# Second-layer groups of 16, 24, 16 and 8 tiles, a buffer of its own for the normalised tiles of the LSTM units, and a new common order

**Profiler page.** The page is one execution under the profiler, slowest core; times in us unless marked ns, Lnnn a source line. Parts: engine busy times, 40 slices in busy tenths (PEclk is TensorE's granted clock), DMA queues, the critical chain, the costliest instruction groups (busy, mean ns, idle before and its releaser), DMA issues.

```text
span 1273.0 us, 25691 instructions
## 1 busy us (share of the span) xinstructions
PE 1071.9 (84%) x7839; PEld 866.9 (68%) x7839; DVE 751.9 (59%) x2181; ACT 703.0 (55%) x1544; POOL 543.8 (43%) x600
## 2 busy tenths in 40 slices
PE   5987269697899899898797778989989979999890
PEld 4743258597788767767674665877866867888790
DVE  7857885617244756566734656686555674674223
ACT  3766265653466566565554445646646655665340
POOL 3045227731776730000077770027464207573654
PEclk9989579898999999999798889999999989999895
DMA  6159224362334422111126420123232212454542
GB/s 168 40 194 357 70 57 126 99 143 63 91 104 120 111 71 55 29 40 47 34 78 211 94 67 26 47 57 96 70 76 70 68 47 83 104 130 111 127 125 80
DMA packets 189036, 120.50 MB, mean 95 GB/s; under 512 B 110234, under 2 KB 170608, under 8 KB 188656
## 3 DMA queue, kind: packets, MB, share of 16 engines
q1 hardware_dynamic: 167792, 71.10, 22.0%
q0 software_dynamic: 21120, 47.81, 12.7%
HBM read 35.21 MB, written 60.42 MB: 75 GB/s over the span
## 4 chain that ended last, share of the span: by engine, by line
PE 58%; DVE 19%; POOL 10%; issue 6%; ACT 5%; DMA 2%; DVEq 0%; ACTq 0%; POOLq 0%; SPq 0%
PE ps L891 18%; POOL slots_in L684 7%; PE ps L875 4%; PE ps L876 4%; PE ps L877 4%; PE ps L955 3%; PE ps L902 3%; PE ps L957 3%; PE ps L956 3%; PE ps L787 2%; PE ps L752 2%; PE ps L761 2%; ACT hid L1216 2%; PE ps L927 2%; POOL arena L697 2%
## 5 line engine op out<-in xcount | busy, mean ns | idle before, releaser
L684 POOL DMA_INDIRECT slots_in<-hid,slot x208 | 208.0, 1000 | 260.1 <-DVE slot L1596 181.9
L697 POOL DMA_INDIRECT arena<-slots_out,slot x256 | 249.0, 973 | 142.4 <-issue 98.2
L1216 ACT ACTIVATE hid<-ps,bsum 128x256 f32<-128x256 f32 (+2 forms) x312 | 155.6, 566 | 130.2 <-PE ps L967 89.2
L875 PE MATMUL ps<-hid,W1h 128*128 128x256 f16 x708 | 200.3, 283 | 14.0 <-DMA hid<-slots_in 11.9
L1167 ACT ACTIVATE arena<-ps,eb 128x256 f32<-128x256 f32 x356 | 144.1, 474 | 117.6 <-PE ps L877 115.7
L876 PE MATMUL ps<-hid,W1h 128*128 128x256 f16 x708 | 200.2, 283 | 0.0
L877 PE MATMUL ps<-hid,W1l 128*128 128x256 f16 x708 | 199.9, 282 | 0.0
L1167 ACT ACTIVATE hid<-ps,eb 128x256 f32<-128x256 f32 x352 | 141.1, 475 | 99.0 <-PE ps L877 97.5
L1618 DVE TENSOR_TENSOR hid<-ps,eb 128x256 f32<-128x256 f32 x177 | 75.1, 424 | 185.8 <-PE ps L891 169.7
L891 PE MATMUL ps<-W,arena 128*128 x1424 | 179.0, 280 | 6.8 <-DVE hid L1618 6.3
L891 PE MATMUL ps<-W,hid 128*128 x1408 | 177.1, 280 | 7.3 <-DVE hid L1618 7.3
(11 more groups left out here) (251 smaller groups left out, 1885.0 us busy)
## 6 DMA issues: line engine op xcount, KB each, us to landing
slots_out<-hid SPq DMA_DIRECT2D x177, 128.0 KB
slots_in<-zero POOLq DMA_DIRECT2D x52, 256.0 KB, 10.7
arena<-in_L_ffn_W SPq DMA_DIRECT2D x16, 256.0 KB, 2.6
arena<-slots_out,slot POOLq DMA_INDIRECT x256
out<-x_tok SPq DMA_DIRECT2D x16, 256.0 KB
slots_in<-hid,slot POOLq DMA_INDIRECT x208, 2.3
hid<-slots_in SPq DMA_TRANSPOSE x177
W_split<-arena SPq DMA_DIRECT2D x16, 128.0 KB, 2.2
```

Of the source, the lines that this page charges most:

```text
L684: pool.indirect_dma_start(slots_in[b], bass.IndirectOffsetOnAxis(ap=slot[:, l, k, t:t + 1], axis=0), lnh[t // 4][:, t % 4, :], None).then_ ...
L697: pool.indirect_dma_start(ygat[:, t % (4 * RINGC), k, :], None, slots_out[inst], bass.IndirectOffsetOnAxis(ap=slot[:, l, k, t:t + 1], axis ...
L875: mm(o, wh, b[:, 0:BLK], start=True, stop=False)
L1216: act.activation(gate[:, gt, 0:w], ps[:, gt, 0:w], ACT.Tanh, scale=(1.0 if gt == 2 else 0.5) / (SC * HSC), bias=bsum[:, (p - 1) * 4 + gt:( ...
```

**Timings so far.**

| what | before |
|---|---|
| median of 3 runs | 1275.88 us (1275.06 to 1277.24) |
| the profiled execution's own time | 1274.74 us |
| its span in the trace | 1273.0 us |
| TensorE (PE) busy | 1071.9 us, 84% |
| VectorE (DVE) busy | 751.9 us, 59% |
| ScalarE (ACT) busy | 703.0 us, 55% |
| GpSimd (POOL) busy | 543.8 us, 43% |
| chain that ended last | PE 58%, DVE 19%, POOL 10%, issue 6%, ACT 5%, DMA 2% |

**Reference program.**

```python
def reference(x, adj, ...):
    x = x + L0_gnn(layernorm(x), adj, ...)
    x = x + L0_ffn(layernorm(x), ...)      # router, top 2 of 8 experts, gelu
    x = x + L1_gnn(layernorm(x), adj, ...)
    x = x + L1_ffn(layernorm(x), ...)      # router, top 2 of 8 experts, gelu
    return x                               # (32, 256, 128) float32

def L1_gnn(x, adj, Wg0, bg0, Wg1, bg1, Wih, Whh, bih, bhh):
    h = relu(einsum('ts,bsh->bth', adj, x @ Wg0 + bg0))
    h = relu(einsum('ts,bsh->bth', adj, h @ Wg1 + bg1))
    for p in range(1, 5):                  # LSTM over windows of p positions
        nw = T // p
        wins = h[:, :nw * p].reshape(B * nw, p, H)
        last = lstm_last(Wih[p - 1], Whh[p - 1], bih[p - 1], bhh[p - 1], wins)
        h = h.at[:, arange(nw) * p + (p - 1), :].set(last)
    return h

def L1_ffn(x, Wg, bg, W1, b1, W2, b2):
    top_w, top_i = top_k(x @ Wg + bg, 2)
    top_w = softmax(top_w)
    return sum over the two chosen experts e of
        top_w * (gelu(x @ W1[e] + b1[e]) @ W2[e] + b2[e])
```

**Patch.** The second layer's groups of tiles become 16, 24, 16 and 8 (before 24, 16, 16, 8); the number of blocks stays 177. `xl` gets a buffer of its own, which also serves as the source of zeros at the start. The normalisation of a unit moves, on both engines, from step F1 to step S; it now waits for the zero fills (unit 0) or for the aggregation of the unit before, and no longer for that unit's LSTM. The first aggregation of a unit on TensorE now waits by itself for the residual add of the unit before and for the placement of finished groups. The common order is new.

```diff
--- before.py
+++ after.py
@@ -24,7 +24,7 @@
 SKIP = 4
 
 BLK = 256
-GROUPS = ((0, 0, 8), (0, 8, 32), (0, 32, 64), (1, 0, 24), (1, 24, 40), (1, 40, 56), (1, 56, 64))
+GROUPS = ((0, 0, 8), (0, 8, 32), (0, 32, 64), (1, 0, 16), (1, 16, 40), (1, 40, 56), (1, 56, 64))
 NI = len(GROUPS)
 NL0 = sum(1 for l, _, _ in GROUPS if l == 0)
 GMAX = max(end - first for _, first, end in GROUPS)
@@ -97,15 +97,15 @@
         self.base, self.k, self.i = self.base + self.per * count, 0, None
 
 
-ORDER = ("....................z........z.........x.xx.x.zxxzz.x...x..xvxxxxx..xx..xxxxxvx.xxz..zxvxz.vxx...x.."
-         ".x.....y........xvxxxxxxvyxxxxxvxxxxxxxxxkx...xxxxxkx.xxzzzzx.xsxxx.vx..x.xxx.xxxz.zx.xzx.xx.xx.x.x."
-         "xx.xxxxx.zvx.xvx.y..xx.xxx..x..xyyyxvk..xxkxxxs.x.xx.x..k..v.yx..xx..xx..xvk..xx..xs.xx...xxx..xvv.."
-         "x..x..xx.x.k...v.x..xx..xxy..xk.x.xx..x..x..xxx.v.x..x..x..xx....xxsx..x.x...........x..x.x.xxx.x..."
-         "..xx..zxxx.xzz.zzzxx.x.x.y.........xkyxx..xy..kxyyx.s.xx.x..k...x....xx..kx..x..x..x..xxx..x..x.y.x."
-         ".xxx.x.xxx.....xx..sx...xx..x.x.xxx..k...k.x..xx..xxx..xsx.x.xxx..x.xzz.zxy.xx.xx..xkx..xx.yz...xxx."
-         "..k...xx..x..xx..yx.x.xx..kx..xy..xxx..xsx..xx..x..xxy..xx..x...x.y.x...x...yxx.xzxz.xz.....xx..xx.x"
-         ".xkx.z.x.x.xx.y...xxx.xxkx.xx.xk.x..yxx.k.xkxx.x.xxx.xy.yxx.x.x..yxx...xxkxx.xxxxxxxxxxxxxzxkzxxxkxx"
-         "xxxxxxxxxxxxxxxxxxxkyxxxxyxyxkyxxykky.kkk")
+ORDER = ("..................................zz..x..x.xxx.zxxzz....z.vzx..xxvxx...xxxxx.xz..vxx..xxxx..xxxxxxy."
+         ".....xxyxx.xxxxk..x.x..vx.x.xxk.xxx.xsx..x.xxvxx.xx.xxxxxzvzzzzzz.vx..xz..xxx.x.vx.xx.xxxxx.xxx.xxvx"
+         "xx.x.xxxxxxxx.y...yvyxxx.x.xx..xykx.y.xkx..xxxsxv.xx.xx.kx....v.xxk..xx.x.xkyx.x.xx.x.xxxk..xx..x..x"
+         "xx..x..xx..xxxs.x.xx.x.xx.....x..v..x.x..x.x.xx.x..s.z..xvx..vvx..xxx.z..x.xxx..xz.xv.zx..xxx..x..xx"
+         "..y........x..x..xxy..k..xxx..k..x..xxx......x..yyxxs.xkxyyx.....x..xx..kxx..k..xxy..kx....x..x....x"
+         "..xx..x.x............x......x.xxx.sz.z.s...xxz..x..xx..kzzz..xxx..x.y.....xxxyy..xx..x..xx.xk.....x."
+         ".xx..xx..x.x.kxx..xxxsx..xx.xx.xxxy..x..x..x..xxx.x.xyx..xx...xx....x.x...xxx.xkk.x.....xx..x.xx.xxx"
+         ".z.x.zxx.xxzz.yyyy...xxx.x.xx..xx..kxx..xxx.x.xxxxx.xy.xxx..xkx.xx.x...xxxx.zxxzxkxxxxxxxxyxxkxxkxxk"
+         "xxxxxxxxxxxxxkxxxyxxxxxxxyyxxyxxkyk.kkykk")
 
 
 def main_steps():
@@ -232,7 +232,9 @@
         one8 = sb("one8", [P, E])
         iota_b = sb("iota_b", [1, NBMAX])
         vec = sb("vec", [P, R_ROWS])
-        zero = sb("zero", [P, 4 * D])
+        xl_raw = sb("xl", [P, QT * D])
+        xl = xl_raw[:, :].rearrange("p (t d) -> p t d", t=QT)
+        zero = xl_raw[:, 0:4 * D]
         act_scratch = sb("act_scratch", [1, 2])
         bn1s = sb("bn1s", [P, 2])
         bn1t = sb("bn1t", [P, 2])
@@ -337,7 +339,7 @@
         gate = g4.rearrange("p (k n) -> p k n", k=4)
         cell = h1T[:, 0:512]
         hcur = h1T[:, 512:1024].bitcast(F16).rearrange("p (s n) -> p s n", s=2)
-        xl = u2 = g4[:, 0:1024].rearrange("p (t d) -> p t d", t=QT)
+        u2 = g4[:, 0:1024].rearrange("p (t d) -> p t d", t=QT)
         zT = g4[:, 1024:2048]
 
         ps = ctx.enter_context(nc.psum_tensor("ps", [P, 8, 512], F32))
@@ -625,7 +627,7 @@
                       allow_small_or_imprecise_dtypes=True).then_inc(constants_made, 1)
             pool.memset(ident16[:, :], 0.0).then_inc(constants_made, 1)
             pool.memset(ejt[:, :, :], 0.0).then_inc(constants_made, 1)
-            pool.memset(zero[:, :], 0.0).then_inc(zero_made, 1)
+            pool.memset(zero, 0.0).then_inc(zero_made, 1)
             pool.memset(act_scratch[:, :], 0.0).then_inc(zero_made, 1)
             pool.wait_ge(constants_made, 10)
             pool.affine_select(out=ident16[:, :], in_=ident16[:, :], compare_op=ALU.not_equal, fill=1.0, base=0,
@@ -897,6 +899,9 @@
                 a = u % 2
                 pe.wait_ge(c_normed_dve, u + 1)
                 pe.wait_ge(c_normed_act, u + 1)
+                if u > 0:
+                    pe.wait_ge(c_added, 2 * u)
+                pe.wait_ge(slots_ready, NL0 + sum(1 for l, _, end in GROUPS if l == 1 and end <= u * UT))
                 for b in range(4):
                     for k in range(2):
                         last = mm(ps[:, b // 2, (b % 2) * T:(b % 2 + 1) * T], xl[:, 2 * b + k, :],
@@ -1180,8 +1185,10 @@
             def normalise_unit(u):
                 t0, h = u % 2 * UT, u // 2 % 2
                 act.wait_ge(c_deviations, u + 1)
+                for i in range(BUFFERS if u == 0 else 0):
+                    act.wait_ge(slots_filled[i], 16 * -(-BUFFER_BLOCKS[i] // 2))
                 if u > 0:
-                    act.wait_ge(state_split, u * NS)
+                    act.wait_ge(c_agg1, 2 * u)
                 for t in range(1, UT, 2):
                     last = act.activation(xl[:, t, :], xt[:, u * UT + t, :], ACT.Identity,
                                           bias=cstat[h][:, 1, t0 + t:t0 + t + 1], scale=crstd[h][:, t0 + t:t0 + t + 1])
@@ -1245,7 +1252,7 @@
                     gelu(s[1], 1)
                 elif s[0] == "V":
                     split_weights(s[1])
-                elif s[0] == "F1":
+                elif s[0] == "S":
                     normalise_unit(s[1])
                 elif s[0] == "F2":
                     copy_aggregate1(s[1])
@@ -1649,6 +1656,11 @@
 
             def normalise_unit(u):
                 t0, h = u % 2 * UT, u // 2 % 2
+                for i in range(BUFFERS if u == 0 else 0):
+                    dve.wait_ge(slots_filled[i], 16 * -(-BUFFER_BLOCKS[i] // 2))
+                if u > 0:
+                    dve.wait_ge(c_agg1, 2 * u)
+                dve.wait_ge(c_deviations, u + 1)
                 for t in range(0, UT, 2):
                     last = ts(xl[:, t, :], xt[:, u * UT + t, :], cstat[h][:, 0, t0 + t:t0 + t + 1],
                               crstd[h][:, t0 + t:t0 + t + 1], ALU.subtract, ALU.mult)
```

**Predicted.** The prediction took TensorE, 84% busy, to bound the kernel. It summed -15 us (buffer) and +5 us (thin filling), with the preparations even, to -10 us: 1266 us, range 1249 to 1284.

**Outcome.** Run time went down by 0.58%.

| what | before | after |
|---|---|---|
| median of 8 runs | 1275.84 us (1275.06 to 1277.24) | 1268.43 us (1264.51 to 1273.35) |
| ratio | 1 | 0.9942, 95% interval 0.9922 to 0.9961 |
| profiled execution, its span | 1274.74 us, 1273.0 us | 1273.35 us, 1271.6 us |
| TensorE busy | 1071.9 us | 1066.9 us |
| TensorE idle in the span (span less busy) | 201.1 us | 204.7 us |

The change saved 7.4 us. The profiled execution of after is the slowest of its eight, so the gain isn't read from its span. A second series (5 runs after, 15 before) gave 1267.46 against 1276.49 us, ratio 0.9931 (0.9918 to 0.9945), with a profile of 1265.9 us.

The account below looks back on a forecast made before the run.

Parts of the forecast that it names:

- What the buffer removes: First aggregation of each unit: waits of 22.3 us for normalised tiles go, less 7 for residual adds; gain about 15 us.
- the 1 us each of the estimate: Ahead of the first aggregation: the residual add of the unit before still costs 1 us for each of seven units.
- all on the path: The claim that the whole gain of about 15 us from the buffer lies on TensorE's path.
- The thin filling of units 3 to 5: Units 3, 4, 5 get about 7, 6, 8 blocks instead of 9, 8, 13; exposed cost 5 us.
- The 92.7 us busy in 100: Blocks spent on units 0 and 1 lie where TensorE was already 92.7 us busy in 100.
- The preparations, called even: Second layer: the first group's 16 tiles stall TensorE less than 24 did, the 24-tile group comes later; net even.
- The strongest case for the other side: Thin filling of units 3 to 5 exposes half of nine blocks and more, late 24-tile preparation 8 us; about 1283 us; slower 0.28.

**Why the prediction was right, and where its account was wrong.**

The forecast was 1266 us, 10 us less than before, and 1268.43 us was measured, 7.4 us less. The largest of its terms took idle time that moved for idle time that goes, and the forecast left out the term through which the time fell, the granted clock. That the sum came so near is in part luck.

- **Main cause.** The normalised tiles are ready before a unit starts, so TensorE no longer waits for them and then works at half clock at the start of a unit, except in unit 5; and the new groups and order can then be used. With the buffer alone the kernel took 1271.99 us (ratio 0.9959), with the new groups and order alone 1304.96 us (ratio 1.022), with both 1267.46 us in the same series (before 1276.49). The parts don't add: the same buffer is worth 4.5 us in the old order and 37.5 us in the new.
- **What the buffer removes.** The step said that 15 of the 22.3 us of waits ahead of the first aggregation would go, all of it on TensorE's path. With the buffer alone 17.1 us of them went; in the whole change 9.0 us (13.3 us left). Of what stayed, six units have 6.4 us, near the 1 us each of the estimate, and 6.9 us is one wait in unit 5, whose normalisation the new order puts right behind the preparation of the second group. The step that failed is "all on the path": with the buffer alone TensorE lost 13.0 us of idle time in the passages (from a unit's last product to the next unit's first) and gained 13.9 us inside the units, in waits for VectorE and ScalarE. The whole idle time of TensorE stayed: 201.1 us before, 204.7 and 204.1 us in the two profiles after, which come from two series.
- **What really fell.** TensorE's busy time fell from 1071.9 to 1066.9 and 1061.8 us, for the same products. Its granted clock has two levels here, 2.4 GHz and half of that. The time at the low one went from 181 to 163 us (medians over the runs); in the profiles TensorE was busy for 105.8 us of it before and for 95.1 and 84.5 us after. Half of these 10.7 and 21.3 us less is 5.4 and 10.7 us, and the busy time fell by 5.0 and 10.1 us: the clock accounts for the whole of it. Before, five of the eight units (0, 1, 2, 4 and 6) ran 3.4 us of their first products at half clock, behind waits of 2.7 to 3.5 us, 17 us in all; with the buffer alone 0.9 us of that is left. In the whole change such stretches remain in unit 5, behind its wait of 6.9 us, and in unit 3, where the clock had fallen ahead of the unit. That this clock is worth time by itself was shown by filling the waits with unused products: in the kernel before that brought 6.9 us (1269.30 us) and left none of these stretches, with every wait in its place, and with the new groups and order alone it brought 12.6 us (1304.96 to 1292.32 us, in two series whose kernel before differs by 0.3 us). The Trainium skill, "TensorE: Matmul & The Clock Gate", section "HAM oscillation — how this bites in real kernels", tells of the same pattern in another kernel: waits between bursts of products drop the engine to half clock, and the penalty is half the time spent there. By that rule 19 us less at the low clock (186 to 167 us in that series) would be worth 9.5 us in the filled kernel before (an estimate from the page's rule and our runs); 6.9 us was measured. The trace agrees with it where TensorE is busy: of the 20.5 us less at the low clock in the two profiles 11.0 us fell on busy time, half of that is 5.5 us, and the units became 5.4 us shorter. The rest fell on idle time, where it costs nothing.
- **What the order costs without the buffer.** 24.9 us of the 37.5 are the waits themselves: from the kernel with the new groups and order alone and its waits filled (1292.32 us) to the whole change (1267.46 us) the passages are 26.2 us shorter. VectorE's normalisation stood behind a residual add, its statistics and a combine, and TensorE waited 35.8 us for it in seven units, up to 8.2 us each. The prediction named no such interplay; it did not matter, since the change brings both parts.
- **The thin filling of units 3 to 5.** Put at 5 us. The traces have 28.5 us of TensorE idle in these units before and 35.0 and 34.1 after, 6.5 and 5.6 us more. The size was right, the reason only in part: the buffer alone, with the filling of before, added 4.1 us here and the new groups and order alone 3.5 us, and unit 3, with seven blocks instead of nine, idled 5 to 6 us less. The 92.7 us busy in 100 that the prediction took for units 0 and 1 were read from 500 to 600 us, where unit 2 runs; units 0 and 1 themselves had 6.4 us idle in 190.7, so the point stands.
- **The preparations, called even.** Without the waits for the normalised tiles, which are counted above, the passage with the first group lost 4.4 us of idle time (10.4 to 6.0 us), and that with the second gained 5.5 us (4.1 to 9.6 us): even within 1.1 us. The wait in unit 5 comes on top of the second. It isn't a plain loss: with that normalisation moved ahead of the preparation the kernel took 1274.47 us, 7.0 us more than the whole change in the same series, because the same work then held up the last LSTM steps of unit 4 and, through them, by 7.6 us, the 48 scatters of 1.0 us each.
- **The sum.** -9.0 us of waits, +6.5 and +1.1 leave 1.4 us of gain, and other idle time ate that: TensorE was idle 3.0 to 3.6 us longer in all. The forecast came near because a term that it overrated and the clock that it left out were of like size. The strongest case for the other side (1283 us) rested on the same thin filling, which did come, and was outweighed.

What stays open: how the 7.4 us divide by place. Up to the first product of unit 0 the changed kernel is 3.4 and 5.4 us shorter in the two profiles, with two blocks less to do there, some 6.2 us. From there to the end of unit 7 it takes 815.3 and 809.5 us against 815.0 before, with these two blocks more, and behind that 1.7 and 3.8 us more. The profiles of after differ by 5.7 us from each other (1271.6 and 1265.9 us), as much as the terms, and 5.1 of it is busy time. Nor was a kernel run with the buffer, the new order and the remaining waits filled.

**What to carry to other kernels.**

Where TensorE is the limit and its clock falls after waits, count busy time and idle time apart: a wait of 3 us that a buffer removes may come back as idle time elsewhere, and the kernel still gain. If a wait can't be removed, products without use, fitted to its length, can keep the clock (6.9 us of 1276 here), but once they outlast the wait they cost what they give, or more. A part can be worth little alone, or do harm, and be worth much with the other (the buffer alone gained 4.5 us, the order alone lost 28.5, both together gained 9.0 in one series): measure the parts with the other part in place too, before one is called useless.

**What the runs showed of the hardware.**

- Waits of 3 us could be enough for the clock to fall. In the kernel before, a wait of 2.9 us ended at 437.8 us, and from 439.0 to 442.5 us TensorE was busy throughout at a granted clock of 0.52. Of the eight waits at the start of a unit those of 2.7, 2.9, 2.9, 2.7 and 3.5 us were followed by 3.4 us at half clock, those of 1.7, 2.9 and 3.0 us (units 3, 5 and 7) were not: the length of the wait alone did not decide it. With the new groups and order alone the clock was at half for 6.9 us around the end of a wait of 6.0 us, 5.2 us of it in busy time, and around the end of one of 8.2 us for 10.2 us, 6.4 us of it busy. So much of the price lies behind the wait, where no list of waits shows it.
- A float32 product of 256 columns stands in the trace as two records of 379 ns with 0.22 us between starts, so 0.44 us of TensorE; whoever counts records takes it for two products.
- The time at the low clock varies between runs of one kernel, and the time with it: 1264.5 to 1273.4 us with 157 to 178 us at the low clock in eight runs of the changed kernel. The kernel before varied as much in one series (1275.2 to 1284.4 us in 17 runs, 186 to 200 us at the low clock), less in the others.
